# Residual rows loaded into the input weights' memory during the last state-space row, with the filter padding and the weight splits moved

## The edit

Four things are altered. The filter block is gone: its work is done by DMA and one GpSimd instruction inside the state-space block, and the first input row and the decay constants are issued ahead of the other constants. The raw output weights get memory of their own (`ysum`, `yz`, `sq`, `xc[1]`, `toep`), are scaled by ScalarE and VectorE as they are split, three of eight pieces at the end of row -1 and five inside row 0. In row 15 VectorE instead of GpSimd computes `yz_lo`. And `x2`, `ke` and `toep` lie where the input weights lay, so that they are loaded during row 15: 15 batch rows of `x1` in eight issues, the operands of the first two head groups, and the last batch row by 16 small loads once it is stored. In the convolution the first query is turned after two steps of TensorE's work instead of ahead of it.

```diff
--- before.py
+++ after.py
...
-        raw_out = flat_mix[:, 0:2 * PIECE].rearrange("p (k d) -> p k d", k=KI)
+
+        upper_ones = causal[:, P:SEQ]
+        later = xc[1][:].rearrange("p c t -> p (c t)")
+        toep_flat = keep["toep"][:].rearrange("p u d -> p (u d)")
+        raw_out = [a[:].rearrange("p u t -> p (u t)") for a in (ysum, yz, sq)]
+        raw_out += [later[:, i * DM:(i + 1) * DM] for i in range(3)] + [toep_flat[:, i * DM:(i + 1) * DM] for i in range(2)]
+        OUT_EARLY = 3
...
+            sp.dma_start(xt[:], io["x"][0].rearrange("(t p) d -> p t d", p=P)).then_inc(x_loaded, 16)
+            sp.dma_start(nega[:], over(io["a_log"], 0, [[0, P], [0, TT], [1, NH]])).then_inc(const_loaded, 16)
+            a, b = pieces[0]
+            sp.dma_start(raw_in[0], io["w_in"][:, :, a:b]).then_inc(in_loaded[0], 16)
             sp.dma_start(convw[:], io["conv_w"]).then_inc(const_loaded, 16)
...
                 if isinstance(n, int) and n < 0:
-                    sp.wait_ge(out_low, KI)
                     sp.wait_ge(in_low, len(pieces))
...
-            sp.wait_ge(in_low, 3)
-            for half in range(2):
-                ks = slice(half * KI // 2, (half + 1) * KI // 2)
-                sp.dma_start(raw_out[:, ks, :], io["w_out"][:, ks, :]).then_inc(wout_loaded[half], 16)
+            for k in range(KI):
+                sp.dma_start(raw_out[k], io["w_out"][:, k, :]).then_inc(wout_loaded[k], 16)
+
+            sp.dma_start(first_long[:, 0:1], io["long_taps"][:, 0:1], allow_slow_non_contiguous=True).then_inc(pad_in, 16)
+            sp.dma_start(first_long[:, 1:2], over(io["long_skip"], 0, [[1, NG], [1, 1]])).then_inc(pad_in, 16)
+            sp.dma_start(io["padded"][:, P + 1:], io["long_taps"][:, 1:]).then_inc(keep["padded"], 16)
+            sp.wait_ge(masks_set, MASKS)
+            for a in (0, P // 2):
+                sp.dma_start(io["padded"][:, a:a + P // 2], causal[P - NG:P, 0:P // 2]).then_inc(keep["padded"], 16)
+            sp.wait_ge(pad_summed, 1)
+            sp.dma_start(io["padded"][:, P:P + 1], first_long[:, 0:1], allow_slow_non_contiguous=True).then_inc(keep["padded"], 16)
             each_row(sp, row)
-            store(BATCH - 1)
-            hold(sp, stored, 16 * BATCH, sp_held)
+
+            sp.wait_ge(proj, ROUNDS * BATCH)
+            sp.wait_ge(keep["padded"], 64)
+            rows = io["x1"].rearrange("(h j) b d -> j b h d", j=GROUP)
+            for j in range(GROUP):
+                sp.dma_start(keep["x2"][j * BATCH:(j + 1) * BATCH - 1, :, :], rows[j, 0:BATCH - 1]).then_inc(keep["x1_most"], 16)
+            for u in range(2):
+                load_ke(sp, io, keep, u, u)
+                load_toep(sp, io, keep, u, u)
+            for t in range(TT):
+                hold(sp, fin, TT * (BATCH - 1) + t + 1, sp_held)
+                sp.dma_start(io["x1"][t * P:(t + 1) * P, BATCH - 1, :], xr[:, t, :]).then_inc(keep["last_stored"][t], 16)
+            rows = io["x1"].rearrange("(h j) b d -> j h b d", j=GROUP)
+            for t in range(TT):
+                hs = slice(t * NG // TT, (t + 1) * NG // TT)
+                hold(sp, keep["last_stored"][t], 16, sp_held)
+                for j in range(GROUP):
+                    p = (j + 1) * BATCH - 1
+                    sp.dma_start(keep["x2"][p:p + 1, hs, :], rows[j:j + 1, hs, BATCH - 1, :]).then_inc(keep["x1_last"][t], 16)
...
+            def add_squares(n, k):
+
+                pool.wait_ge(yhi_ready, 2 * (KI * n + k + 1))
...
                         gate(n, k)
-                        low(n, k)
+                        if ahead:
+                            low(n, k)
+                            add_squares(n, k)
+                        elif k > 0:
+                            add_squares(n, k - 1)
...
+            def split_out(k):
+                act.wait_ge(norm_loaded, 16)
+                act.wait_ge(wout_loaded[k], 16)
+                nc.scalar.activation(wt["out_hi"][:, k, :], raw_out[k], ACT.Copy, scale=normw[:, k:k + 1]).then_inc(out_high, 1)
 
             def row(n, u, ssm, ahead, load):
                 m, v = n + 1, 1 - u
                 for k in range(KI):
                     if not ssm and k in SPLIT_Z:
                         split_in(SPLIT_Z[k])
-                    if not ssm and k == 5:
-                        split_out()
+                    if isinstance(n, int) and n == 0:
+                        if k <= OUT_EARLY:
+                            act.wait_ge(out_low, OUT_EARLY + k)
+                        if k + OUT_EARLY < KI:
+                            split_out(k + OUT_EARLY)
+                    if not ssm and k >= KI - OUT_EARLY:
+                        split_out(k - (KI - OUT_EARLY))
                     if ssm:
...
-            def split_out():
-
-                dve.wait_ge(norm_loaded, 16)
-                for k in range(KI):
-                    dve.wait_ge(wout_loaded[2 * k // KI], 16)
-                    nc.vector.tensor_scalar(raw_out[:, k, :], raw_out[:, k, :], normw[:, k:k + 1], None, ALU.mult).then_inc(wout_scaled, 1)
-                for k in range(KI):
-                    dve.wait_ge(out_high, k + 1)
-                    nc.vector.tensor_tensor(wt["out_lo"][:, k, :], raw_out[:, k, :], wt["out_hi"][:, k, :].bitcast(F32),
-                                            ALU.subtract).then_inc(out_low, 1)
-
-                dve.wait_ge(in_low, len(pieces))
+            def split_out(k):
+
+                dve.wait_ge(out_high, k + 1)
+                nc.vector.scalar_tensor_tensor(wt["out_lo"][:, k, :], raw_out[k], normw[:, k:k + 1],
+                                               wt["out_hi"][:, k, :].bitcast(F32), ALU.mult, ALU.subtract).then_inc(out_low, 1)
+
+            def low(n, k):
+
+                dve.wait_ge(yhi_ready, 2 * (KI * n + k) + 1)
+                nc.vector.tensor_tensor(yz_lo[:, k % 2, :], yz[:, k % 2, :], yz_hi[:, k % 2, :].bitcast(F32),
+                                        ALU.subtract).then_inc(ylo_ready, 1)
 
             def row(n, u, ssm, ahead, load):
                 m, v = n + 1, 1 - u
                 late = ssm and not (isinstance(n, int) and n == 0)
                 for k in range(KI):
+                    if isinstance(n, int) and n == 0 and k == 0:
+                        dve.wait_ge(out_low, OUT_EARLY)
                     if ssm:
                         add_skip(n, u, k)
+                    if not ahead and k > 0:
+                        low(n, k - 1)
...
+                if not ssm:
+                    for k in range(OUT_EARLY):
+                        split_out(k)
...
+                if isinstance(n, int) and n == 0:
+                    pe.wait_ge(out_low, max(k + 1, OUT_EARLY))
...
-def pad_kernels(nc, io):
...
-            sp.dma_start(taps[:, P:], io["long_taps"]).then_inc(loaded, 16)
-            sp.dma_start(skip[:], over(io["long_skip"], 0, [[1, NG], [1, 1]])).then_inc(loaded, 16)
-            sp.wait_ge(cleared, 1)
-            sp.wait_ge(summed, 1)
-            sp.dma_start(io["padded"], taps[:]).then_inc(stored, 16)
-            sp.wait_ge(stored, 16)
...
+def load_ke(eng, io, keep, h, u):
+    gb, ke = GROUP * BATCH, keep["ke"]
+    eng.dma_start(ke[:, u, :, 0:gb], io["ctx"][h]).then_inc(keep["ke_loaded"][u], 16)
+    eng.dma_start(ke[:, u, :, gb:], io["ctx"][h][:, :, 0:EXT * BATCH - gb]).then_inc(keep["ke_loaded"][u], 16)
+
+
+def load_toep(eng, io, keep, h, u):
+    eng.dma_start(keep["toep"][:, u, :], over(io["padded"][h], 1, [[1, P], [1, DM]])).then_inc(keep["toep_loaded"][u], 16)
...
-            for u in range(2):
-                load_ke(u, u)
-                load_toep(u, u)
...
             def stats(t):
-                g = next(g for g, (a, b) in enumerate(NORMS) if a <= t < b)
-                act.wait_ge(x1_loaded[g], 16)
+                act.wait_ge(keep["x1_most"], 16 * GROUP)
+                act.wait_ge(keep["x1_last"][TT * t // NG], 16 * GROUP)
...
-            for g, (a, b) in enumerate(NORMS):
-                act.dma_start(x2[:, a:b, :], io["x1"].rearrange("(h j) b d -> (j b) h d", j=GROUP)[:, a:b, :]).then_inc(x1_loaded[g], 16)
+            squares(0, 0, 0)
...
+                    if lb == 1 and h == 0:
+                        turn_q(0, 0)
...
             pe.wait_ge(masks_set, 2)
-            turn_q(0, 0)
-            pe.wait_ge(cls_loaded, 16)
             for h in range(NG):
+                if TURN_AT.get(h) and TURN_AT[h][0] == 0:
+                    pe.wait_ge(cls_loaded, 16)
                 body(h)
...
-    pad_kernels(nc, io)
+    with ExitStack() as held:
+        sb = lambda name, shape, dt=F32: held.enter_context(nc.sbuf_tensor(name, shape, dt))
+        sem = lambda name: held.enter_context(nc.semaphore(name))
+
+        with ExitStack() as first:
+            high, low = (first.enter_context(nc.sbuf_tensor(name, [P, KD, DPROJ], F32R)) for name in ("win_hi", "win_lo"))
+        x2, ke, toep = sb("x2", [P, NG, DM]), sb("ke", [P, 2, KD, EXT * BATCH]), sb("toep", [P, 2, DM])
```

(98 more changed lines are left out.)

## The computation

```python
# x: (16, 256, 512); ctx_2048: (16, 256, 512)
def ssm(x):                                   # per batch row
    z, xBC, dt = split(x @ W_in.T); dt = softplus(dt + dt_bias)
    xBC = silu(conv_b + causal_conv4(xBC, conv_w))
    h_t = h_{t-1} * exp(dt*A) + dt * B_t x_t;  y_t = C_t h_t + D * x_t
    y = y * silu(z); y = y * rsqrt(mean(y*y) + 1e-5) * norm_w
    return y @ W_out.T
def long_conv(k, v, q):                       # k = v = ctx, heads of 8
    kv = einsum('bhil,bhjl->bijhl', k, v)
    y = irfft(rfft(kv, 2L) * rfft(ssm_kernel, 2L))[..., :L] + kv * D
    return einsum('bijhl,bhil->bjhl', y, q)
x = x + ssm(layernorm(x))
x = x + long_conv(ctx, ctx, layernorm(x))
x = x + moe(layernorm(x))                     # top 2 of 12, 8 routed experts
```

## Where the time went without the edit

| what | value |
|---|---|
| three runs | 1800.57, 1800.82, 1803.28 us, median 1800.82 |
| profiled execution | 1802.44 us, its span 1800.7 us |
| busy | TensorE 1552.2, VectorE 1187.2, GpSimd 941.7, ScalarE 898.2 us |
| mean granted TensorE clock | 0.932 of full |
| TensorE busy in 50 to 88 us (end of row -1) | 23.33 of 38 us, granted clock 0.73 |
| TensorE busy in 926 to 933 us (row 15) | 6.41 of 7 us, granted clock 0.85 |
| TensorE busy in 947 to 971 us (hand-over) | 0 us, granted clock mostly 0.50 |
| DMA rate in 951 to 976 us | 316 to 373 GB/s |
| load of `x2` from `x1` | 8.39 MB in five issues |

### Its profile

The page is one execution under the profiler, slowest core; times in us unless marked ns, Lnnn a source line. Parts: engine busy times, 40 slices in busy tenths (PEclk is TensorE's granted clock), DMA queues, the critical chain, the costliest instruction groups (busy, mean ns, idle before and its releaser), DMA issues. The chain is left out here.

```text
span 1800.7 us, 30384 instructions
## 1 busy us (share of the span) xinstructions
PE 1552.2 (86%) x8720; PEld 1132.3 (63%) x8721; DVE 1187.2 (66%) x2321; ACT 898.2 (50%) x2052; POOL 941.7 (52%) x1101
## 2 busy tenths in 40 slices
PE   4699999999999989999973889999998837999994
PEld 3678878787878878877852455566565536434441
DVE  5587877887778977789834898889886665000000
ACT  3575766666666767667643434444433342322221
POOL 0144444544445434444453787878776406566653
PEclk9799999999999999999996999999998855999997
DMA  5222122222122221222217111222242166344442
GB/s 177 82 85 91 57 93 97 96 90 91 59 105 92 99 93 55 95 96 96 79 41 241 51 48 44 66 72 62 78 118 84 65 208 218 69 77 76 79 74 47
DMA packets 104505, 164.01 MB, mean 91 GB/s; under 512 B 30208, under 2 KB 56832, under 8 KB 104128
## 3 DMA queue, kind: packets, MB, share of 16 engines
q1 hardware_dynamic: 86224, 126.39, 21.6%
q0 software_dynamic: 9376, 19.55, 6.2%
q10 hardware_dynamic: 8784, 16.78, 2.5%
HBM read 125.91 MB, written 35.74 MB: 90 GB/s over the span
## 5 line engine op out<-in xcount | busy, mean ns | idle before, releaser
L1415 PE MATMUL conv_whole<-kv,toep 128*128 128x512 f32 x640 | 357.3, 641 | 24.0 <-DVE prods L1301 24.0
L820 PE MATMUL ring<-xn_hi,win_hi 128*128 128x256 f32 x1088 | 326.4, 300 | 5.1 <-DVE xn_lo L606 2.6
L820 PE MATMUL ring<-xn_lo,win_hi 128*128 128x256 f32 x1088 | 312.6, 287 | 0.0
L820 PE MATMUL ring<-xn_hi,win_lo 128*128 128x256 f32 x1088 | 311.7, 287 | 0.0
L377 POOL TENSOR_TENSOR yz<-ysum,zs 128x256 f32<-128x256 f32 x128 | 120.2, 939 | 311.9 <-DVE ysum L713 311.9
L619 DVE SCALAR_TENSOR_TENSOR xc<-xraw,convw,xc 128x256 f32<-128x256 f32 x384 | 239.1, 687 | 0.0
L1417 PEld LDWEIGHTS conv_half<-kv,toep 128*128 128x128 f32 x640 | 126.0, 197 | 161.9 <-issue 161.9
L820 PEld LDWEIGHTS ring<-xn_hi,win_hi 128*128 128x128 f32 x1088 | 212.1, 195 | 21.4 <-issue 12.0
L820 PEld LDWEIGHTS ring<-xn_lo,win_hi 128*128 128x128 f32 x1088 | 212.8, 196 | 0.8
L820 PEld LDWEIGHTS ring<-xn_hi,win_lo 128*128 128x128 f32 x1088 | 211.8, 195 | 0.0
L487 ACT ACTIVATE mix<-mix,cum_neg 128x256 f32<-128x256 f32 (+1 forms) x512 | 183.9, 442 | 5.6 <-POOL mix L398 5.3
(11 more groups left out here) (253 smaller groups left out, 3363.7 us busy)
## 6 DMA issues: line engine op xcount, KB each, us to landing
mix<-sums SPq DMA_DIRECT2D x64, 768.0 KB, 4.4
xt<-in_x SPq DMA_DIRECT2D x16, 512.0 KB, 3.6
xr<-in_x SPq DMA_DIRECT2D x16, 512.0 KB, 3.8
x<-xr SPq DMA_DIRECT2D x16, 512.0 KB, 2.8
ke<-in_ctx SPq DMA_DIRECT2D x32, 256.0 KB, 4.0
toep<-padded SPq DMA_DIRECT2D x32, 256.0 KB, 3.8
xn<-xn_b ACTq DMA_DIRECT2D x32, 256.0 KB, 2.0
out<-x SPq DMA_DIRECT2D x32, 256.0 KB, 3.5
```

The lines of the kernel that those rows point to most:

```text
L820: mm = nc.tensor.matmul(out, l[a], r[b], start=i == 0, stop=i == len(pairs) - 1)
L1415: nc.tensor.matmul(yw[lb][:], toep[:, u, (lb - mb) * P:(lb - mb + 1) * P], kv[:, u, mb, 0:WB], start=mb == 0, stop=mb == lb)
```

## Expected

TensorE was taken as never idle in steady state-space rows, leaving gains only at four seams: start 5, first row 10, splits minus 3, last row 4, hand-over 6, summing to 22 us faster: 1779 us, range 1769 to 1790.

## Timing with the edit

The edit cost 2.4% of the run time.

| | before | after |
|---|---|---|
| median (runs) | 1800.69 us (4 runs) | 1843.32 us (4 runs, 1842.36 to 1846.99) |
| ratio | 1 | 1.0239, 95% interval 1.022 to 1.0258 |
| span of the profiled execution | 1800.7 us | 1845.3 us |
| TensorE busy | 1552.2 us | 1550.0 us |

The kernel became slower by 43 us, with nearly the same busy time on TensorE.

The account below looks back on a forecast made before the run.

Parts of the forecast that it names:

- term for the early loads: At the hand-over to the convolution: 7.9 MB loaded ahead at 360 GB/s need 22 us from about 920 and cost nothing.
- strongest way to slower: Loads fill the queue 40 us, delaying last store and small loads; convolution 20 us later, row 0 stalled: 1806 us, chance 0.03.
- hand-over: From the state-space rows to the convolution: residual rows loaded ahead cost nothing, block ends near 950 to 955; net minus 6 us.
- Start: Kernel opening: without the filter block and with x and decay constant queued first, first norm starts near 11, minus 5 us.
- First row: First state-space row: the broadcast load's wait for the output weights' split and 2.5 us like it go, minus 10 us.
- five splits: Inside row 0: splitting five weight pieces there, and three after the row before, gives back about 3 us together.
- Last row: Last state-space row: with the split on VectorE instead of GpSimd, TensorE's own 2.6 us should set the step, minus 4 us.
- premise under them: State-space rows in steady state: TensorE is never idle, so the change acts only at start, first row, last row and hand-over.

## Afterwards

### Why the prediction was wrong

The forecast was 22 us faster, 1779 us; the kernel took 1843.32 us, 2.4% slower.

**Main cause: the early loads ran at 104 GB/s because each wrote 15 neighbouring partitions.** The step of the forecast that failed is its term for the early loads. It took 360 GB/s for them, the rate at which the kernel before loaded the same rows, and so 22 us for 7.9 MB, hidden under row 15. That rate belonged to loads over all 128 partitions; at 104 GB/s the same bytes need 76 us. After the change all 16 DMA engines were busy from 919 to 992 us at 101 to 115 GB/s, the operands of the convolution stood behind them in the same queue, and the last batch row's store, ready at about 944 us, was issued at 994.10. The convolution's first product came at 1023.00 instead of 976.53 us, and this stretch alone, from the last sums to that product, grew by 47.9 us. Three runs show the cause. With only the destination changed to every eighth partition, the rate was 179 to 204 GB/s and the store went out at 965.82. With loads over 128 partitions the rate was 362 to 388 GB/s while the row ran, the store went out at 944.80, and the kernel took 1792.80 us, 0.48% faster than before. With the loads back at their old place it took 1797.49 us, 0.23% faster than before.

The three measured rates, 104, 179 to 204 and 362 to 388 GB/s, go with the partitions that a load writes: 15 neighbours, 15 eight apart, and all 128. Why the rate follows them was not tried.

**The forecast's strongest way to slower had the right mechanism and a price far too low.** It said that the loads fill the queue, hold up the last store and then the small serial loads, and start the convolution 20 us late: 1806 us, with a chance of 0.03. The first product was 46.5 us late. The queue was named as shared, but the rate in it was never priced for the new shape.

**The sixteen small loads were noted but not summed.** They took 10.31 us, nearly all issue time on SP: made as two loads, 1.86 us, and from the last sums to the first product 18.99 us instead of 29.13. The forecast's minus 6 for the hand-over was, with loads at full rate, minus 2.6 (29.13 against 31.72), and with two small loads minus 12.7, of which some 1.8 came from loads that had begun sooner in that execution. The forecast's own working did not carry its figure either: if the 11 to 12 us that it gave to the work behind the block's end (950 to 955 us) were all of it, the first product came 10 to 15 us sooner, not 6. In the two runs with loads over 128 partitions that work took 13.4 us.

**Start: minus 5 forecast, 3.3 measured, then 0.5.** The first norm began at 12.40 instead of 15.67 us. But TensorE's first 256-column products then took 0.41 us each until 32 us, where before they had dropped to 0.28 us by 28.5 us, and VectorE's split of the next weight piece began at 35.15 us in place of 35.14. At 55 us the lead was 0.54 us. That the slower products used up the lead is read from these times and was not tried.

**First row: minus 10 forecast, minus 7.8 measured.** The load that spreads the decay sums over the partitions (`mix` from `sums`) was issued at 52.02 instead of 65.55 us and the late transposes began at 70.80 instead of 79.14. This step held. By the end of row 0 the lead was 5.8 us, so up to 2.5 us went inside it, near the 3 forecast for the five splits there; the splits were not left out to see whether all of it is theirs.

**Last row: minus 4 forecast, plus 2 to 4 measured.** Between the sums of row 14 and of row 15 lay 32.82 us instead of 29.19. The forecast took GpSimd's 3.2 us a step as the limit and TensorE's 2.6 as the next. The 3.2 us hold only for the steps around a stretch with a granted clock of 0.50; at 1.00 the step before was 2.95 us, so there was less to gain. And VectorE does the low part only after the next head pair's sum, which waits 2.62 us a step for TensorE's products, while TensorE's output projection waits 0.95 us for the low part: a loop through both, of 3.43 us a step. With the low parts on GpSimd again and loads over 128 partitions the step was 2.94 us and the row 29.87. The split on VectorE costs 2.1 us in rows with 6.8 us of low clock (31.30 against 29.19) and 2.9 us in rows with 10.2 us of it (32.78 against 29.87). The 32.82 us of the kernel after the change hold 10.2 us of low clock, as do the 32.78 us of the kernel with loads over 128 partitions and two small ones; so the 1.5 us over 31.30 are not from the rate of the loads. What made the low clock last longer was not tried.

**What the terms add up to.** With the loads over 128 partitions and their 16 small ones the terms so measured come to 0.5 + 7.8 - 2.5 - 2.1 + 2.6 = 6.3 us, where the forecast had 22; that kernel's median was 8.6 us under the 1801.45 us of the kernel before beside it. So the rate explains the loss, and the other terms together were sized about three times too high. The premise under them, that TensorE is never idle in the rows between, held nearly: before the change it was busy 92 to 94% of the time from 400 to 700 us.

### What to carry to other kernels

A DMA rate read from a trace need not hold for another shape, here 104 instead of 360 GB/s: before a load is cut otherwise, look at which partitions each piece writes (here 104 GB/s into 15 neighbours, about 180 into 15 eight apart, 362 to 388 over all 128), and keep pieces over all 128 partitions by cutting the free dimension instead. A load moved ahead of its use pays only if it has drained before something on the path needs its queue: here a store of 0.5 MB waited 50 us behind loads at 104 GB/s, while behind loads at 362 to 388 GB/s it went out 0.8 us after the last sums began. Many small issues at the end of a block cost their issue time, here 10.3 us for sixteen against 1.86 us for two. An operation moved to an idle engine can still close a loop, if that engine does it behind work that waits for the same consumer: here the step grew from 2.95 to 3.43 us.

### What the runs showed of the hardware

- Sixteen DMA engines at a busy share of 1.00 moved 104 GB/s into 15 neighbouring partitions, about 180 into 15 partitions eight apart, and 362 to 388 over 128. The share read about 1.00 in all three, so it does not tell a slow transfer from a fast one; the GB/s column does.
- Behind the loads at 104 GB/s an issue on SP took 8.98 us for a `ke` load, behind those at 362 to 388 GB/s 2.59, and 0.62 us in the kernel before, with nothing ahead of it in SP's queue. That is about the time in which one early load drains (an estimate: 0.98 MB at 104 GB/s is 9.5 us, 1.05 MB at 380 GB/s is 2.8 us).
- TensorE's early products of 256 columns ran at 0.41 us for some 11 us after the change and some 3 us before, though the granted clock reads 1.00 in both stretches. They followed each other every 0.21 us. Such products took the same 0.41 us at a granted clock of 0.50 (45.2 to 46.9 us of the kernel before), and 0.28 us, one every 0.12 us, later at 1.00. What made the early ones slower was not tried.
- The last sums of row 14 began between 906.8 and 915.0 us in the six profiled kernels after the change, whose code up to there is nearly the same. Differences of a microsecond or two must be read inside one stretch, not from totals.
- Inside one stretch they can still be the clock's. After row 14's sums the granted clock read 0.50 for 6.8 us in one execution and 10.2 us in another of the same code, and row 15 took 31.30 and 32.78 us. Steps at a granted clock of 1.00 were alike to 0.03 us (3.41 to 3.44 with the low parts on VectorE).
